# The feed-forward phase's 1024-wide rows in two halves of 512, with a new order of work on all engines

## What was changed

The dequantising step, gelu, the absolute maximum and the rounding each take 512 columns at a time, with a semaphore step for each half. The two maxima go to two columns of `ff_scales`, and a new VectorE `tensor_tensor` joins them. TensorE announces each half of the hidden product, and its transposes of a half wait only for that half's rounding. All places in DUE and TURNS are renumbered, in the other phases too; a few of those lines are shown.

```diff
     "gpsimd": {
-        (FFN, "round"): (35, 45, 50, 59),
+        (FFN, "round"): (36, 37, 46, 47, 52, 53, 62, 63),
...
     "scalar": {
-        (FFN, "gelu"): (67, 75, 82, 94),
-        (FFN, "turned_0"): (73, 83, 88, 97),
-        (FFN, "turned_1"): (74, 84, 89, 98),
+        (FFN, "gelu"): (66, 67, 73, 76, 82, 84, 97, 98),
+        (FFN, "turned_0"): (74, 86, 91, 101),
+        (FFN, "turned_1"): (75, 87, 92, 102),
...
     "vector": {
-        (FFN, "hidden"): (83, 98, 115, 146),
-        (FFN, "max"): (91, 92, 93, 110, 112, 114, 119, 120, 121, 149, 150, 151),
+        (FFN, "hidden"): (84, 85, 100, 102, 121, 122, 155, 156),
+        (FFN, "max"): (89, 92, 94, 95, 96, 104, 114, 115, 117, 118, 126, 127, 128, 129, 130, 158, 159, 160, 161,
+            162),
...
     "tensor": {
-        (CROSS, "probs"): (111, 113, 123, 125, 135, 137, 167, 175),
+        (CROSS, "probs"): (112, 113, 124, 125, 136, 138, 160, 162),
...
-    fs = sb("ff_scales", [P, 2, 8])
+    fs = sb("ff_scales", [P, 2, 10])
...
+    def half_of(u, half):
+
+        return wide[:, u % 2, half * F1 // 2:(half + 1) * F1 // 2]
+
+    def gpsimd(e, part, i):
         if part == "round":
-            e.wait_ge(s.h_scaling, 3 * u + 3)
-            e.tensor_scalar(wide[:, p], wide[:, p], fs[:, p, 7:8], ROUND, ALU.mult, ALU.add).then_inc(s.h_rounded, 1)
+            u, half = divmod(i, 2)
+            e.wait_ge(s.h_scaling, 5 * (u + 1))
+            e.tensor_scalar(half_of(u, half), half_of(u, half), fs[:, u % 2, 7:8], ROUND, ALU.mult,
+                            ALU.add).then_inc(s.h_rounded, 1)
...
         if part == "hidden":
-            e.wait_ge(s.hidden, u + 1)
+            u, half = divmod(i, 2)
+            e.wait_ge(s.hidden, 2 * u + half + 1)
             e.wait_ge(s.out_scale, u + 1)
             if past(u - 1):
-                e.wait_ge(s.h_turned, 2 * (u - 1))
-            elif u == 0:
+                e.wait_ge(s.h_turned, 2 * (u - 2) + half + 1)
+            elif i == 0:
                 e.wait_ge(k.loaded["late"], 16)
-            for n in range(2):
-                at = slice(n * F1 // 2, (n + 1) * F1 // 2)
-                m = e.scalar_tensor_tensor(out=wide[:, p, at], in0=half_bank(u, n), scalar=fs[:, p, 2:3],
-                                           in1=k.b1[:, at], op0=ALU.mult, op1=ALU.add)
-            m.then_inc(s.pre, 1)
+            e.scalar_tensor_tensor(out=half_of(u, half), in0=half_bank(u, half), scalar=fs[:, u % 2, 2:3],
+                                   in1=k.b1[:, half * F1 // 2:(half + 1) * F1 // 2], op0=ALU.mult,
+                                   op1=ALU.add).then_inc(s.pre, 1)
         if part == "max":
-            u, step = divmod(i, 3)
+            u, step = divmod(i, 5)
             p = u % 2
-            if step == 0:
-                e.wait_ge(s.gelu, u + 1)
-                e.tensor_reduce(fs[:, p, 4:5], wide[:, p], X, ALU.max, apply_absolute_value=True).then_inc(s.h_scaling, 1)
-            if step == 1:
-                e.wait_ge(s.h_scaling, 3 * u + 1)
+            if step < 2:
+                e.wait_ge(s.gelu, 2 * u + step + 1)
+                e.tensor_reduce(fs[:, p, 8 + step:9 + step], half_of(u, step), X, ALU.max,
+                                apply_absolute_value=True).then_inc(s.h_scaling, 1)
+            if step == 2:
+                e.wait_ge(s.h_scaling, 5 * u + 2)
+                e.tensor_tensor(fs[:, p, 4:5], fs[:, p, 8:9], fs[:, p, 9:10], ALU.max).then_inc(s.h_scaling, 1)
+            if step == 3:
+                e.wait_ge(s.h_scaling, 5 * u + 3)
                 e.reciprocal(fs[:, p, 5:6], fs[:, p, 4:5]).then_inc(s.h_scaling, 1)
                 e.tensor_scalar(fs[:, p, 6:7], fs[:, p, 4:5], k.wscale[:, 1:2], None, ALU.mult).then_inc(s.h_out_scale, 1)
...
         def half_turned(half):
-            e.wait_ge(s.h_rounded, u + 1)
+            e.wait_ge(s.h_rounded, 2 * u + half + 1)
...
         if part == "gelu":
-            e.wait_ge(s.pre, u + 1)
-            nc.scalar.activation(wide[:, u % 2], wide[:, u % 2], ACT.Gelu_apprx_tanh).then_inc(s.gelu, 1)
+            u, half = divmod(u, 2)
+            e.wait_ge(s.pre, 2 * u + half + 1)
+            nc.scalar.activation(half_of(u, half), half_of(u, half), ACT.Gelu_apprx_tanh).then_inc(s.gelu, 1)
```

More of the change, by code:

```diff
@@ L75 @@
         (ALIBI, "load"): (2, 3, 7, 8),
[L76 to L77 removed]
+        (WIDE, "load"): (13, 14, 17, 22),
+        (CROSS, "load"): (19, 23, 27, 34),
         (EXPERTS, "store"): (50, 51, 52, 53),
@@ L95 @@
[L95 to L101, removed]
+        (ALIBI, "shift"): (1, 3, 4, 5, 6, 8, 12, 14),
@@ new lines @@
+        (ALIBI, "rows"): (2, 7, 17, 18),
+        (ALIBI, "rstd"): (10, 11, 15, 16, 22, 23, 26, 28),
+        (WIDE, "rstd"): (24, 25, 32, 33, 38, 39, 49, 50),
+        (FFN, "rows"): (35, 40, 45, 67),
+        (FFN, "round"): (36, 37, 46, 47, 52, 53, 62, 63),
+        (FFN, "rstd"): (43, 44, 54, 55, 56, 60, 70, 71),
+        (FOURIER, "cross"): (59, 68, 76, 82),
+        (FOURIER, "rstd"): (64, 65, 72, 73, 80, 81, 88, 89),
+        (CROSS, "rows"): (69, 74, 83, 104),
+        (CROSS, "shift"): (78, 79, 85, 86, 92, 93, 103, 105),
@@ L102 @@
+        (CROSS, "sum"): (87, 96, 108, 117),
+        (CROSS, "rstd"): (90, 91, 97, 99, 109, 112, 118, 119),
+        (EXPERTS, "rstd"): (120, 122, 123, 124, 125, 126, 127, 128),
+        (ROUTING, "exp"): (94, 107, 116, 121),
+        ("split", "low"): (9, 13, 19, 20, 21, 27, 29, 30, 31, 34, 41, 42, 48, 51, 57, 58, 61, 66, 75, 77, 84,
+            95, 98, 100, 101, 102, 106, 110, 111, 113, 114, 115),
     },
     "scalar": {
-        (ALIBI, "keys"): (1, 3, 15, 21),
-        (ALIBI, "exp"): (4, 6, 9, 13, 20, 22, 35, 37),
@@ L134 @@
[L134 to L138, removed]
+        (ALIBI, "keys"): (1, 2, 15, 21),
+        (ALIBI, "exp"): (3, 7, 8, 13, 20, 25, 31, 36),
+        (ALIBI, "probs"): (6, 11, 16, 19, 23, 29, 40, 44),
+        (ALIBI, "values"): (10, 14, 22, 35),
@@ new lines @@
+        (ALIBI, "o_turned"): (18, 28, 42, 52),
+        (WIDE, "x_turned"): (32, 41, 54, 65),
+        (WIDE, "queries"): (38, 46, 59, 70),
+        (WIDE, "values"): (43, 53, 61, 78),
+        (WIDE, "exp"): (45, 55, 63, 77),
+        (WIDE, "probs"): (48, 58, 64, 79),
+        (FFN, "x_turned"): (62, 71, 80, 93),
+        (FFN, "gelu"): (66, 67, 73, 76, 82, 84, 97, 98),
+        (FFN, "turned_0"): (74, 86, 91, 101),
+        (FFN, "turned_1"): (75, 87, 92, 102),
+        (FOURIER, "x_turned"): (83, 94, 100, 108),
@@ new lines @@
+        (FOURIER, "square"): (88, 99, 104, 110),
+        (FOURIER, "turned"): (96, 105, 111, 121),
+        (CROSS, "x_turned"): (107, 114, 124, 133),
+        (CROSS, "keys"): (109, 120, 131, 141),
+        (CROSS, "values"): (115, 125, 136, 146),
+        (CROSS, "exp"): (116, 117, 127, 128, 135, 138, 160, 161),
+        (CROSS, "probs"): (118, 119, 129, 130, 139, 140, 165, 166),
+        (CROSS, "o_turned"): (126, 137, 152, 190),
+        (EXPERTS, "silu"): (134, 142, 144, 147, 149, 150, 153, 156, 157, 159, 162, 164, 167, 171, 174, 176, 178,
+            179, 181, 183, 184, 185, 187, 188, 189, 191, 193, 194, 195, 197, 198, 202, 203, 205, 206, 207, 209,
+            210, 211, 212, 213, 214, 217, 219, 220, 221, 223, 224),
@@ new lines @@
+        (EXPERTS, "h_high"): (148, 154, 163, 172, 180, 182, 186, 192, 196, 200, 201, 204, 208, 215, 216, 218,
+            222, 225, 226, 227),
+        (ROUTING, "x_high"): (132, 155, 177, 199),
+        ("prepare", "fourier"): (4, 9, 12, 33),
+        ("prepare", "heads_turned"): (17, 24),
+        ("prepare", "heads_scales"): (37,),
+        ("prepare", "ffn_round"): (47, 49, 50, 56),
+        ("split", "high"): (5, 26, 27, 30, 34, 39, 51, 57, 60, 68, 69, 72, 81, 85, 89, 90, 95, 103, 106, 112,
+            113, 122, 123, 143, 145, 151, 158, 168, 169, 170, 173, 175),
@@ L160 @@
[L160 to L175, removed]
@@ L184 @@
[L184 to L196, removed]
+        (ALIBI, "keys"): (1, 2, 13, 21),
+        (ALIBI, "biased"): (3, 5, 6, 9, 18, 19, 29, 30),
+        (ALIBI, "largest"): (4, 7, 8, 10, 20, 23, 31, 34),
@@ new lines @@
+        (ALIBI, "inverses"): (14, 25, 41, 52),
+        (ALIBI, "outputs"): (15, 27, 43, 53),
+        (ALIBI, "o_projected"): (22, 35, 54, 65),
+        (ALIBI, "stats"): (24, 26, 36, 38, 55, 57, 67, 69),
+        (ALIBI, "apply"): (32, 40, 60, 79),
+        (WIDE, "keys"): (42, 50, 71, 98),
+        (WIDE, "max"): (45, 58, 77, 103),
+        (WIDE, "negated"): (46, 61, 78, 105),
+        (WIDE, "inverses"): (56, 73, 81, 116),
+        (WIDE, "outputs"): (59, 76, 87, 120),
+        (WIDE, "sum"): (63, 80, 97, 123),
@@ new lines @@
+        (WIDE, "stats"): (64, 66, 82, 83, 99, 101, 124, 125),
+        (WIDE, "apply"): (68, 86, 106, 131),
+        (FFN, "quantise"): (70, 72, 74, 75, 88, 90, 91, 93, 107, 108, 110, 113, 134, 140, 142, 144),
+        (FFN, "hidden"): (84, 85, 100, 102, 121, 122, 155, 156),
```

(127 more changed lines are left out.)

107 lines of the change are left out of this document (11 added, 96 removed).

## The program it belongs to

```python
def quantize_rowwise(x):
    absmax = jnp.max(jnp.abs(x), axis=1, keepdims=True)
    q = jnp.clip(_round_ste(x * (Q / absmax)), -Q, Q)
    return (q, absmax)
...
X1 = x.reshape(-1, x.shape[-1])
X1_q, sX1 = quantize_rowwise(X1)
# 256 -> 1024 with W1, dequantised, + B1
# gelu (tanh form)
# quantize_rowwise over the 1024 columns
# 1024 -> 256 with W2, dequantised, + B2
```

## Where the time went without the edit

| | |
|---|---|
| measured time | 222.28 us, median of 3 runs (221.17 to 223.27) |
| profiled execution: its time | 223.19 us |
| its span, slowest core | 220.9 us (all cores 217.8 to 220.9) |
| granted TensorE clock, by core | 0.981 to 0.996 |
| PE busy | 197.4 us, 89% |
| DVE busy | 158.8 us, 72%, 479 instructions |
| ACT busy | 133.7 us, 61%, 311 instructions |
| POOL busy | 91.6 us, 41%, 132 instructions |

### Its profile

One profiled execution on the slowest core, in us unless ns is written; L12 is line 12 of the kernel. 1 busy time (PEld: TensorE's weight loads), 2 busy tenths in 40 slices (PEclk: granted clock), 3 DMA queues, 4 the chain that ended last, 5 costly groups with the idle time before them and its releaser, 6 DMA issues.

```text
span 220.9 us, 4824 instructions; the slowest of 8 cores (217.8 to 220.9 us)
## 1 busy us (share of the span) xinstructions
PE 197.4 (89%) x1723; PEld 151.1 (68%) x1723; DVE 158.8 (72%) x479; ACT 133.7 (61%) x311; POOL 91.6 (41%) x132
## 2 busy tenths in 40 slices
PE   6497999999988796788979799999999999999990
PEld 6486887988866554465666657677777777677780
DVE  2029898997689889999989967889247665573632
ACT  2022958999878986485598969577971425323310
POOL 2015514934554772955555519557431140310101
PEclk9999999999999999999999969999999999999998
DMA  6999993140770411431111001303000000000000
GB/s 155 323 316 319 350 288 102 42 114 11 161 148 17 111 39 37 75 105 40 37 42 37 0 3 28 86 3 111 3 0 3 0 3 24 0 3 0 24 28 24
DMA packets 9815, 17.73 MB, mean 80 GB/s; under 512 B 1600, under 2 KB 8896, under 8 KB 9280
## 3 DMA queue, kind: packets, MB, share of 16 engines
q1 hardware_dynamic: 9792, 17.43, 27.9%
HBM read 16.90 MB, written 0.52 MB: 79 GB/s over the span
## 4 chain that ended last, share of the span: by engine, by line
PE 68%; DVE 11%; ACT 7%; DMA 5%; issue 4%; POOL 3%; SPq 1%; POOLq 0%; DVEq 0%; ACTq 0%
PE ps L1576 20%; PE ps L1601 10%; PE ps L775 6%; PE ps L743 4%; PE ps L1588 3%; PE ps L784 3%; PE ps L809 3%; DMA h_x_t<-in_x_t 3%; PE ps L818 2%; PE ps L1285 2%; DMA w_staged<-in_experts 2%; PE ps L1060 2%; DVE ff_scales L1247 2%; DVE h_k_masked L930 1%; PE ps L791 1%
## 5 line engine op out<-in xcount | busy, mean ns | idle before, releaser
L1576 PE MATMUL ps<-w_hi,shared 128*128 128x352 f16 x192 | 42.3, 316 | 0.0
L1610 ACT ACTIVATE ex_silu<-ps 128x176 f32<-128x176 f32 x48 | 15.2, 320 | 31.4 <-PE ps L1576 28.0
L642 POOL TENSOR_TENSOR w_lo<-w_staged,w_hi 128x400 f16<-128x400 f32 x32 | 30.2, 953 | 9.5 <-ACT w_staged L637 9.5
L1642 DVE SCALAR_TENSOR_TENSOR shared<-ex_silu,ex_coefs,ps 128x176 f32<-128x176 f32 x48 | 18.7, 391 | 13.0 <-ACT ex_silu L1610 12.8
L990 POOL TENSOR_TENSOR h_scores<-h_scores,h_row_max 128x512 f32<-128x512 f32 x16 | 16.6, 1045 | 21.9 <-DVE h_row_max L897 21.9
L1601 PE MATMUL ps<-w_hi,shared 128*128 128x256 f16 (+1 forms) x136 | 24.9, 273 | 0.0
L1576 PEld LDWEIGHTS ps<-w_hi,shared 128*128 128x128 f16 x192 | 18.0, 98 | 8.9 <-issue 1.4
L1576 PE MATMUL ps<-w_lo,shared 128*128 128x352 f16 x96 | 22.5, 316 | 0.0
L1654 DVE TENSOR_TENSOR shared<-ps,shared 128x512 f16<-128x512 f32 (+1 forms) x20 | 12.0, 602 | 10.2 <-ACT shared L1625 10.1
L1601 PE MATMUL ps<-w_lo,shared 128*128 128x256 f16 (+1 forms) x68 | 18.5, 272 | 0.0
L636 ACT ACTIVATE w_hi<-w_staged 128x400 f16<-128x400 f32 x32 | 17.1, 535 | 0.6 <-DMA w_staged<-in_experts 0.5
(11 more groups left out here) (236 smaller groups left out, 504.0 us busy)
## 6 DMA issues: line engine op xcount, KB each, us to landing
w_staged<-in_experts SPq DMA_DIRECT2D x32, 200.0 KB, 2.5
shared<-in_ffn SPq DMA_DIRECT2D x1, 2048.0 KB, 25.5
shared<-in_four SPq DMA_DIRECT2D x1, 1600.0 KB, 13.3
w_late<-in_late SPq DMA_DIRECT2D x1, 1483.0 KB, 17.2
w_c<-in_c SPq DMA_DIRECT2D x1, 1024.0 KB, 20.3
early<-in_a_qk SPq DMA_DIRECT2D x1, 512.0 KB, 4.9
h_x_t<-in_x_t SPq DMA_DIRECT2D x4, 128.0 KB, 12.1
early<-in_a_vo SPq DMA_DIRECT2D x1, 512.0 KB, 7.8
```

The costliest lines, as they stand in the source:

```text
L642: e.tensor_tensor(k.w_lo[:, cols], we[:, i % STAGED, :], k.w_hi[:, cols], ALU.subtract).then_inc(k.w_lo_done, 1)
L1576: m = e.matmul(unit_bank(i)[:, 0:2 * FE], xt[:, u % 2, a, n, :], gu[c][:, n, unit, :], start=(a + c + n == 0), stop=(a == 1 and n == KC - 1))
L1610: nc.scalar.activation(act[:, i % 2], unit_bank(i)[:, 0:FE], ACT.Silu, scale=LOGIT).then_inc(s.silu, 1)
L1642: e.scalar_tensor_tensor(out=h[:, u % 2, unit * FE:(unit + 1) * FE], in0=act[:, i % 2], scalar=co[:, u % 2, min(unit, E8):min(unit, E8) + ...
```

## Forecast, written ahead of the run

The prediction took VectorE and TensorE's waits on it as the bound where the change acts. A gain of 2.0 us less 0.6 of cost, about 1.4, with the new order at zero, made 222.3 into 220.9 us, range 218.3 to 223.8.

## Timing with the edit

The edit cost 1.3% of the run time.

The changed kernel took 225.73 us in the median of 4 runs (224.86 to 227.22), the kernel before 222.46 us beside it. The ratio is 1.0126, with a 95% interval of 1.0076 to 1.0177: 1.3% slower. The profiled execution has a span of 224.1 us against 220.9.

What follows compares the result with a forecast made beforehand.

Steps and rivals of the forecast that it cites:

- What bounds the kernel there: From 80 to 100 us VectorE (busy 18.49 of 20) and TensorE's waits on it bound the kernel, not yet matmuls.
- The gain of the split: In the feed-forward tiles, most of TensorE's 2.2 us of waits for the rounding can go, about 2 us.
- The price of the added VectorE work: One joining instruction per feed-forward tile, priced like the reciprocal's 0.17 us: 0.7 us over four tiles, nearly all felt.
- The new order as zero: In all other phases the new order moves small parts a few places: taken as zero, spread about 2 us.
- The strongest way to the other side: Freed waits not refilled, 0.7 us paid in full, 1 to 2 us wait in fourth tile's attention parts: about 224.5 us.

## Review

### Why the prediction was wrong

The main cause of the 1.3%: the new order of work. The same halved instructions in the old order took the time of the kernel before (ratio 0.9996, interval 0.9958 to 1.0035), and in the new order 1.0126. Against the halved instructions in the old order, the profiled execution of the changed kernel shows where: the fourth tile's norm behind the WIDE phase starts 1.3 us later in the mean of 8 cores (79.8 against 78.5); from there to its norm behind the Fourier phase a core at full clock takes 44.8 us against 44.2 to 44.3; and on 6 of 8 cores TensorE's clock falls in this stretch, which makes it 46.0 to 46.3.

The clock fell behind a wait of TensorE of 2.49 us. The new order lets GpSimd's split of a weight block and its bias addition run beside two small VectorE instructions of the Fourier phase at 97.8 us, which then take 0.96 and 0.65 us instead of 0.19 each, and TensorE waits for what follows them. With these two GpSimd parts moved back alone, the wait was 1.27 us, the clock fell there on no core, and the kernel was 0.5% slower than before (1.0051, interval 1.0026 to 1.0077) and not 1.3% (1.0126): 0.75 points, or 1.7 us of 223, of which the intervals of the two ratios leave 0.2 to 1.3 points (an estimate). Beyond the clock this is not seen to save anything: the stretch took 45.0 to 45.1 us, against 44.8 on the two cores of the changed kernel that kept full clock behind the wait of 2.49, as the moved bias addition now came late and TensorE had a new wait of 1.37 us behind the shortened one. With the old order kept up to 57 us, the WIDE norm starts at 78.6 us in the mean and the loss is 0.7% (1.0069), 0.6 points less. That the two savings add up was not run, and why the early order delays the WIDE norm was not followed up.

- **What bounds the kernel there** was read rightly: from 80 to 100 us VectorE is the fullest engine (19.21 us busy of 20 after, 18.49 before), TensorE waits on it, and from 150 to 170 us TensorE is busy for all 20 in both kernels. The loss was indeed made ahead of the expert stretch.
- **The gain of the split** was put at 2 us, from TensorE's wait of 2.2 us for the rounding. That wait fell to 0.4 us in the changed kernel, as forecast, but the time did not follow. With the split in the old order it stayed at 1.9 us, and the one for VectorE's Fourier coefficients grew from 0.65 to 1.6. Where the sum asked for 1.4 us less, the time was the same, and the stretch from the WIDE to the FOURIER norm took 44.2 to 44.3 us at full clock, against 42.5 to 42.9 in the kernel before. This step failed too. The time of the slowest core hides it, as the kernel before lost about 1.4 us behind this stretch on its three slowest cores to a fall of the clock that this run did not have. Whether the split prevents that fall or it was chance is not shown.
- **The price of the added VectorE work** was mis-sized. The join of the two maxima was set at 0.17 us a tile, like a reciprocal. It took 0.6 us in the median and 2.1 us in all, while the reciprocal took 0.16 in each tile. The join reads two SBUF tensors. As a reduction over two neighbouring columns, which reads one, it took 0.14 to 0.16 us in every tile. The Trainium skill, "SBUF — State Buffer", section "SBUF: two separate sides", says that a VectorE instruction with two SBUF inputs and a GpSimd instruction that reads SBUF exclude each other from a shared pair of ports for the whole of the instruction that was first; the trace agrees, with 0.96 us beside a GpSimd instruction of 0.94 that began 0.03 us earlier. The second reduction of a tile, which the sum left out, added 0.14 us more a tile (2 x 0.675 against 1.21). The join did not decide the time: with the reduction the changed kernel was at 1.0109 and no longer at 1.0126, within the noise, and the stretch at full clock 0.5 to 0.6 us shorter, although the joins had become 1.5 us shorter in all.
- **The new order as zero** is the step that failed and that made the loss: it came to 1.3% against the split in the old order. It was dismissed because parts moved by a few places only. But where a GpSimd instruction starts decides whether a VectorE one is held up: in one order it started 0.03 us before the Newton step, which took 0.96 us, in another 0.23 us behind the end of the last step, which took 0.19. With the new order from 57 to 92 us alone the ratio was 0.9987, behind 92 us alone 0.9945, and from 57 us on, where both long steps met GpSimd and the clock fell on 6 of 8 cores, 1.0069. These three kernels also have their PSUM banks assigned anew.
- **The strongest way to the other side**, added VectorE work paid in full and a new wait of 1 to 2 us in the attention parts of the fourth tile for 224.5 us, was near by its number. The wait came, with 2.5 us, elsewhere: in the Fourier phase's second tile, ahead of the fourth tile's W2 product in TensorE's order. What this sum lacked is the clock: behind the wait of 2.49 us TensorE's granted clock was 0.83 in the mean from 95 to 105 us on 6 of 8 cores (part of that stretch at the lower of its two levels, 1.2 GHz), and the next eight W2 matmuls took 1.91 us on the core shown. On the two cores that kept 1.00, which is 2.4 GHz, they took 1.04 behind the same wait, and so they did on all 8 behind the wait of 1.27 us.

### What to carry to other kernels

When a change renumbers the order of work everywhere, the order is the change: price it by what each engine will be doing beside the others in the full stretch, not by how far parts move. In this kernel small VectorE instructions with two SBUF operands took 0.15 to 0.2 us alone and up to the end of GpSimd's instruction when they met one, so keep them out of a chain that an engine waits for; a join of two columns can be a reduction, which was never held up here. Before cutting an instruction in two for its latency, ask which wait stands next in the same engine's queue: here the time won at one wait was lost at the next. And compare the cores of one execution as well as the slowest times: a fall of the clock on some of them can cover a change of the same size.
